# A graph and LSTM megakernel: the same jobs, listed in another order on every engine

## The edit

New lists and new banks.

The five job lists are replaced. The jobs, their instructions and their data are the same; the order on TensorE, ScalarE, VectorE, GpSimd and the DMA queue differs, and nearly every TensorE job has another PSUM bank. The semaphore counts that each job waits for are worked out from the lists. Of each list the beginning and the end are shown, of GpSimd's the whole.

```diff
 PE_ORDER = """
-    U0@0 U1@1 W@23 Z0@4 Z1@5 U2@6 Y0@7 Y1@0 U3@1 Z2@2 Z3@3 1: U0@4 0: P@5 Y3@6 H1@1 Y2@3 H0@0 H3@2 H2@7 E@51
-    L102@643 L100@027 L101@643 L103@027 1: U1@1 Z0@5 0: L200@643 L201@027 1: Z1@5 Y0@4 0: LN@1 1: U2@6 0: L210@3205
-    L211@1742 1: Y1@6 Z2@0 U3@3 Y2@5 0: L301@714 L300@206 1: Z3@3 2: U0@1 0: L311@5470 L310@2631 1: Y3@5 0:
...
-    L311@2416 2: SC@7 3: L310@0354 L321@2160 2: AB1@7 AB0@3 3: L320@5162 L400@043 L401@715 2: MW0@6 MW1@2 3:
-    L410@4017 2: O0@3 O2@5 O1@2 3: L411@4601 L420@7324 2: O3@6 3: L421@0175 N0@2 L430@6431 N1@0 L431@7526 N2@4 N3@3
-    GM0@1057 GM1 GM2 GX2 GX1 GX0 GX3 Q0@2 Q1@6 V1@4 V0@3 SC@5 AB1@0 AB0@1 MW1@7 MW0@2 O1@4 O0@6 O2@3 O3@5
+    U0@0 W@12 U1@3 Z0@4 U2@5 Y0@6 Z1@7 U3@0 Y1@1 H0@2 Z2@3 1: U0@4 0: Z3@7 H1@6 Y2@5 Y3@0 1: Z0@1 0: P@3 1: U2@2 0:
+    H2@7 1: Y0@4 0: H3@5 1: Z2@1 0: E@03 L100@672 L102@451 L101@672 1: Y2@4 2: U0@5 0: L103@103 2: Z0@6 0: L200@724
+    L201@510 LN@3 1: U1@6 0: L210@7241 L211@5032 1: Z1@7 0: L301@416 1: U3@5 Y1@0 0: L300@321 L311@4672 1: Z3@5 0:
...
+    L320@4152 2: O0@6 O2@0 3: L401@731 L400@452 2: O3@6 3: L411@3170 N1@4 L410@5263 L421@1704 N0@5 N2@2 L420@6170
+    L431@3456 L430@1702 GM0@4351 N3@7 GM1 GM2 GX1 GX3 GX2 GX0 Q1@0 Q0@2 V1@6 V0@7 SC@3 AB0@1 AB1@5 MW0@4 MW1@0 O1@6
+    O0@2 O2@7 O3@3
 """
 ACT_ORDER = """
-    CA0 CA1 CA2 CA3 X0 X1 W U0 X2 U1 X3 Z0 Z1 LW 1: X0 0: Y1 U2 Y0 U3 1: X1 0: Z3 Z2 1: U0 X2 0: H1 Y3 Y2 H0 H3 H2
...
-    TC321 R310 R321 g320 i320 f320 o320 TC320 g400 i400 g401 R320 i401 TC400 o400 o401 TC401 2: MW1 MW0 3: i410 g410
-    f410 o410 TC410 i411 g411 f411 2: F0 3: o411 i420 TC411 f420 2: F1 3: o420 g420 2: F2 3: TC420 g421 i421 f421
-    o421 2: F3 3: TC421 i430 g430 f430 o430 A0 TC430 g431 i431 f431 XH0 o431 TC431 A1 XH1 A2 XH2 XH3 GX2 GX1 GX0 GX3
-    Q0 Q1 V1 V0 SC MW1 MW0 F1 F0 F2
+    CA0 CA1 X0 CA3 CA2 X1 W U0 X2 X3 U1 Z0 1: X0 0: U2 Y0 Z1 LW U3 1: X1 0: Y1 H0 1: X2 U0 0: Z2 Z3 H1 Y2 Y3 1: Z0
...
+    g321 f321 o321 TC321 R321 g320 i320 f320 o320 2: F1 3: TC320 g401 o401 i401 i400 g400 R320 2: F0 3: TC401 o400
+    TC400 2: F2 3: i411 g411 f411 o411 TC411 i410 g410 f410 2: F3 3: TC410 i421 g421 f421 o410 o421 TC421 A1 i420
+    g420 f420 XH1 o420 TC420 A0 XH0 g431 i431 f431 i430 g430 f430 TC431 o430 o431 TC430 A2 XH2 XH3 GX1 GX3 GX2 GX0
+    Q1 Q0 V1 V0 SC MW0 MW1 F1 F0 F2
 """
 DVE_ORDER = """
-    CA0 CA1 CA2 CA3 U0 U1 W Z0 Z1 Y0 Y1 LW U2 U3 KEYS Z3 Z2 YL1 YL0 P Y3 H1 Y2 YL3 1: U0 0: YL2 H0 H3 H2 E C102 C100
-    C101 S102 S100 S101 C103 D100 D101 1: Z0 0: D102 S103 1: U1 0: EA C200 D103 S200 1: Z1 0: C201 D200 1: Y0 YL0 0:
-    S201 1: U2 0: D201 C210 S210 C211 1: Y1 Z2 0: S211 1: YL1 0: D210 D211 1: Y2 U3 YL2 0: C301 C300 S301 1: Z3 0:
...
-    2: MW1 MW0 3: R401 C410 D401 2: O0 3: S410 R410 2: VT0 O1 3: D410 2: VT1 3: C411 2: O2 VT2 O3 3: R411 S411 C420
-    D411 2: VT3 3: R420 C421 S420 N0 D420 ST0 S421 R421 C430 N1 D421 ST1 S430 C431 N2 S431 ST2 N3 ST3 A3 XL3 GX2 GX1
-    GX0 GX3 Q0 Q1 SCA SCB AB1 AB0 MW1 MW0 VT1 VT0 VT2 VT3 F3
+    CA0 CA1 CA3 CA2 U0 W Z0 U1 Y0 Z1 YL0 U2 Y1 LW U3 YL1 Z2 Z3 H0 1: U0 0: KEYS Y2 Y3 1: Z0 0: YL2 YL3 P H1 H2 1: Y0
+    U2 YL0 Z2 0: H3 E C100 C102 C101 1: Y2 0: S100 S101 1: YL2 0: D100 D101 2: U0 0: S102 C103 2: Z0 0: D102 S103 EA
+    C200 D103 S200 C201 D200 S201 D201 C210 1: U1 0: S210 D210 C211 1: Z1 0: S211 C301 D211 S301 1: Y1 0: D301 1: U3
...
+    R400 D401 S400 2: VT3 3: D400 C411 N1 S411 R411 D411 C410 ST1 C421 R410 S410 R421 D410 N0 S421 ST0 C420 D421 N2
+    S420 R420 D420 ST2 C431 C430 S431 S430 N3 ST3 A3 XL3 GX1 GX3 GX2 GX0 Q1 Q0 SCA SCB AB0 AB1 MW0 MW1 VT1 VT0 VT2
+    VT3 F3
 """
 POOL_ORDER = """
-    X0 X1 X2 X3 LW 1: X0 X1 X2 0: E 1: X3 2: X0 X1 X2 0: RS0 3: X0 0: RS1 RS2 2: X3 3: X1 0: RS3 G 3: X2 X3 0: RT2
-    RT3 RT0 RT1 1: RS2 RS0 RS1 RS3 G RT1 RT2 RT3 RT0 2: RS1 RS2 RS3 RS0 G RT0 RT1 RT2 RT3 3: RS0 RS1 XL0 RS2 XL1 RS3
-    XL2 RT1 RT0 RT2 RT3
+    X0 X1 X2 X3 1: X0 0: LW 1: X1 X2 2: X0 0: E 2: X2 1: X3 2: X1 0: RS0 2: X3 0: RS1 3: X0 0: RS2 3: X1 0: RS3 G 3:
+    X3 X2 0: RT2 RT0 RT3 RT1 1: RS2 RS0 RS1 RS3 G RT3 RT2 RT1 RT0 2: RS2 RS0 RS1 RS3 G RT1 RT0 RT2 RT3 3: RS1 RS0
+    XL1 XL0 RS2 XL2 RS3 RT1 RT0 RT2 RT3
 """
...
```

More of the change, by code:

```diff
@@ L76 @@
 PE_ORDER = """
-    U0@0 U1@1 W@23 Z0@4 Z1@5 U2@6 Y0@7 Y1@0 U3@1 Z2@2 Z3@3 1: U0@4 0: P@5 Y3@6 H1@1 Y2@3 H0@0 H3@2 H2@7 E@51
-    L102@643 L100@027 L101@643 L103@027 1: U1@1 Z0@5 0: L200@643 L201@027 1: Z1@5 Y0@4 0: LN@1 1: U2@6 0: L210@3205
-    L211@1742 1: Y1@6 Z2@0 U3@3 Y2@5 0: L301@714 L300@206 1: Z3@3 2: U0@1 0: L311@5470 L310@2631 1: Y3@5 0:
-    L321@4702 L320@6315 N0@4 L401@702 2: Z0@3 0: L400@165 2: U2@0 0: N1@7 N2@4 L411@2651 L410@7406 2: U1@2 0:
-    L421@5147 2: Z1@0 0: L420@3612 2: U3@5 0: L431@4073 L430@6125 1: H1@0 H0@4 H2@7 H3@3 2: Y0@1 0: N3@6 2: Z2@2 1:
@@ L82 @@
[L82 to L91, removed]
@@ new lines @@
+    L201@510 LN@3 1: U1@6 0: L210@7241 L211@5032 1: Z1@7 0: L301@416 1: U3@5 Y1@0 0: L300@321 L311@4672 1: Z3@5 0:
+    L310@3106 1: Y3@4 0: L321@7253 L320@1064 N0@2 2: U1@7 0: L400@531 L401@064 N1@2 N2@5 2: Z1@1 U2@3 0: L410@7642
+    L411@5013 2: U3@6 0: L420@7420 L421@5136 L430@7420 L431@1536 1: H0@4 H1@7 2: Y0@2 0: N3@0 1: H3@1 H2@5 2: Y1@3
+    Z2@6 Z3@4 1: L100@702 L102@156 L101@730 L103@215 L200@630 3: U1@7 0: GX3@1 GX0@5 1: L201@436 L210@0125 0: GX2@3
+    GX1@4 2: Y3@6 1: L211@1025 0: Q1@4 1: L301@371 3: Z1@6 0: V0@0 Q0@2 V1@5 1: L300@473 0: SC@1 1: L311@0256 3:
@@ new lines @@
+    U0@7 1: L310@4321 3: U3@0 0: AB0@5 AB1@6 2: Y2@3 1: L321@4216 0: MW1@5 1: L320@0427 0: MW0@1 3: Z0@6 1: L401@530
+    0: O3@4 O2@2 O0@7 1: L400@153 L411@0467 0: O1@5 3: U2@1 1: L410@2340 L421@6753 L420@2407 N2@6 N0@5 L431@3241
+    L430@6072 2: H0@3 1: N1@4 2: H1@1 1: N3@5 2: H3@0 H2@6 3: Y1@7 Y0@2 2: L100@435 L102@106 L103@473 L101@521 3:
+    Z2@0 2: L200@645 L201@213 1: GX3@7 GX0@4 GX1@6 3: Z3@1 1: GX2@5 2: L210@3216 L211@4731 1: Q1@2 V0@6 Q0@0 2:
+    L301@547 3: Y3@3 1: SC@1 2: L300@625 3: Y2@0 1: V1@4 2: L311@7265 1: AB1@1 AB0@3 2: L310@4627 1: MW1@5 MW0@0 2:
@@ new lines @@
+    L321@3146 1: O3@2 2: L320@7501 1: O2@3 O1@4 2: L401@625 L400@701 1: O0@3 2: L411@6524 L410@7103 L421@6452
+    L420@7103 N2@4 L431@6521 L430@7034 N0@6 N1@5 3: H1@2 2: N3@1 3: H2@0 H0@7 H3@3 L100@465 L101@120 L102@734
+    L103@651 L200@203 2: GX0@7 GX2@4 GX1@6 3: L201@520 2: GX3@3 3: L210@4652 L211@3104 2: Q0@6 Q1@5 3: L301@273 2:
+    V0@1 SC@0 V1@4 3: L300@625 L311@7314 2: AB1@2 AB0@0 3: L310@6734 2: MW1@1 MW0@5 3: L321@2607 2: O1@3 3:
+    L320@4152 2: O0@6 O2@0 3: L401@731 L400@452 2: O3@6 3: L411@3170 N1@4 L410@5263 L421@1704 N0@5 N2@2 L420@6170
@@ L95 @@
+    L431@3456 L430@1702 GM0@4351 N3@7 GM1 GM2 GX1 GX3 GX2 GX0 Q1@0 Q0@2 V1@6 V0@7 SC@3 AB0@1 AB1@5 MW0@4 MW1@0 O1@6
+    O0@2 O2@7 O3@3
 """
 ACT_ORDER = """
-    CA0 CA1 CA2 CA3 X0 X1 W U0 X2 U1 X3 Z0 Z1 LW 1: X0 0: Y1 U2 Y0 U3 1: X1 0: Z3 Z2 1: U0 X2 0: H1 Y3 Y2 H0 H3 H2
-    i102 g102 o102 i100 g100 o100 i101 g101 TC102 TC100 TC101 o101 i103 g103 R100 o103 R101 R102 1: U1 0: TC103 1:
-    X3 Z0 0: g200 i200 R103 o200 TC200 g201 i201 R200 1: Z1 0: TC201 LN 2: X0 1: Y0 0: o201 1: U2 0: g210 R201 f210
@@ L125 @@
-    f410 o410 TC410 i411 g411 f411 2: F0 3: o411 i420 TC411 f420 2: F1 3: o420 g420 2: F2 3: TC420 g421 i421 f421
-    o421 2: F3 3: TC421 i430 g430 f430 o430 A0 TC430 g431 i431 f431 XH0 o431 TC431 A1 XH1 A2 XH2 XH3 GX2 GX1 GX0 GX3
-    Q0 Q1 V1 V0 SC MW1 MW0 F1 F0 F2
+    CA0 CA1 X0 CA3 CA2 X1 W U0 X2 X3 U1 Z0 1: X0 0: U2 Y0 Z1 LW U3 1: X1 0: Y1 H0 1: X2 U0 0: Z2 Z3 H1 Y2 Y3 1: Z0
+    U2 2: X0 0: H2 1: Y0 0: H3 1: Z2 0: i100 g100 o100 i102 g102 o102 i101 g101 o101 TC100 TC101 1: Y2 0: R100 R101
@@ new lines @@
+    TC102 2: U0 X2 0: i103 g103 o103 R102 TC103 2: Z0 0: i200 g200 R103 o200 g201 TC200 i201 o201 R200 LN TC201 g210
+    i210 R201 f210 1: X3 0: o210 1: U1 0: TC210 i211 R210 g211 f211 o211 TC211 g301 i301 o301 R211 1: Z1 0: TC301 2:
+    X1 0: R301 1: U3 0: g300 i300 o300 1: Y1 0: TC300 g311 i311 f311 R300 o311 TC311 1: Z3 0: R311 i310 g310 f310
+    o310 TC310 1: Y3 0: R310 g321 i321 f321 o321 TC321 i320 g320 R321 f320 o320 TC320 R320 2: U1 0: i400 o400 g400
+    g401 o401 TC400 A0 i401 2: X3 Z1 0: TC401 3: X0 2: U2 0: g410 i410 f410 A1 o410 g411 i411 f411 TC410 o411 TC411
@@ new lines @@
+    A2 2: U3 3: X1 0: i420 g420 f420 o420 TC420 g421 i421 f421 o421 TC421 g430 i430 f430 o430 TC430 i431 g431 f431
+    o431 TC431 1: H0 H1 2: Y0 1: H3 0: A3 1: H2 2: Z2 Y1 1: i100 g100 o100 i102 TC100 g102 o102 R100 TC102 g101 o101
+    i101 g103 o103 TC101 R102 2: Z3 1: g200 i200 o200 R101 TC200 3: X3 0: GX3 1: R200 0: GX0 1: i103 g201 i201 TC103
+    o201 TC201 R103 g210 i210 R201 f210 3: U1 1: o210 0: GX2 GX1 1: TC210 R210 2: Y3 1: i211 g211 f211 o211 0: Q1 1:
+    TC211 g301 i301 o301 R211 0: V0 Q0 1: TC301 0: V1 3: Z1 1: R301 g300 i300 o300 TC300 g311 i311 f311 R300 o311 0:
@@ new lines @@
+    SC 1: TC311 3: X2 U0 1: g310 i310 f310 o310 R311 3: U3 1: TC310 R310 i321 g321 f321 o321 TC321 0: MW1 2: Y2 1:
```

(40 more changed lines are left out.)

22 lines of the change are left out of this document (19 added, 3 removed).

## What the kernel has to compute

```python
# x [16, 512, 128], adj [512, 512], all float32
h = relu(einsum('ts,bsh->bth', adj, x @ Wg0 + bg0))
h = relu(einsum('ts,bsh->bth', adj, h @ Wg1 + bg1))
for p in range(1, 5):                      # four LSTMs, over windows of p rows
    wins = h[:, :nw * p].reshape(B * nw, p, H)          # nw = T // p
    last = lstm_last(Wih[p-1], Whh[p-1], bih[p-1], bhh[p-1], wins)
    h = h.at[:, arange(nw) * p + (p - 1)].set(last)
x = layernorm(x + h)
Xq, Xv = x @ W_lin.T, x @ W_val.T          # attention over 256 edges, 4 heads
e = einsum('behd,hd->beh', leaky_relu(Xq[:, src] + Xq[:, dst], 0.2), a)
attn = segment_softmax(e + log(adj[src, dst] + 1e-8), src)
x = layernorm(x + segment_sum(attn * Xv[:, dst], src) @ W_out.T)
```

## The kernel as it stood

| what | value |
|---|---|
| time, median of 3 | 508.89 us (508.08 to 508.98) |
| the profiled execution | 505.43 us, its span 503.6 us |
| TensorE matmul busy (PE) | 453.4 us, 90% of the span |
| TensorE weight load busy (PEld) | 391.6 us, 78% |
| VectorE busy (DVE) | 383.8 us, 76% |
| ScalarE busy (ACT) | 355.6 us, 71% |
| GpSimd busy (POOL) | 93.2 us, 19% |
| chain that ended last | PE 55%, DVE 23%, ACT 11%, issue 5%, DMA 3%, POOL 2% |

### One profiled run, no edit

One profiled execution on the slowest core, in us unless ns is written; L12 is line 12 of the kernel. 1 busy time (PEld: TensorE's weight loads), 2 busy tenths in 40 slices (PEclk: granted clock), 3 DMA queues, 4 the chain that ended last, 5 costly groups with the idle time before them and its releaser, 6 DMA issues.

```text
span 503.6 us, 7621 instructions
## 1 busy us (share of the span) xinstructions
PE 453.4 (90%) x2524; PEld 391.6 (78%) x2524; DVE 383.8 (76%) x974; ACT 355.6 (71%) x733; POOL 93.2 (19%) x110
## 2 busy tenths in 40 slices
...
GB/s 236 194 53 46 1 21 107 21 22 3 71 55 0 43 66 0 1 0 2 80 109 43 21 85 0 1 2 104 106 57 70 0 1 0 3 145 24 0 0 83
DMA packets 29386, 23.64 MB, mean 47 GB/s; under 512 B 2546, under 2 KB 25460, under 8 KB 29092
## 3 DMA queue, kind: packets, MB, share of 16 engines
...
## 4 chain that ended last, share of the span: by engine, by line
PE 55%; DVE 23%; ACT 11%; issue 5%; DMA 3%; POOL 2%; SPq 0%; POOLq 0%; DVEq 0%; ACTq 0%
PE ps L1009 10%; PE ps L1011 10%; PE ps L1010 10%; PE ps L1065 6%; PE ps L1061 5%; PE ps L1062 5%; ACT gates L576 5%; DVE stats L851 3%; PE ps L1156 2%; PE ps L1201 1%; DVE mv L854 1%; DVE rec L843 1%; DMA x_in<-x 1%; DVE cell L804 1%; DMA res<-adjT 1%
## 5 line engine op out<-in xcount | busy, mean ns | idle before, releaser
L576 ACT ACTIVATE gates<-ps,lbias 128x256 f32<-128x256 f32 (+3 forms) x312 | 160.4, 573 | 28.3 <-PE ps L1065 26.3
L534 POOL TENSOR_TENSOR rstd<-rstd,half_c 128x4 f32<-128x4 f32 x32 | 35.1, 1098 | 293.5 <-DVE rstd L857 293.5
L1009 PE MATMUL ps<-h_t,wl_s 128*128 128x256 f32 (+3 forms) x240 | 81.4, 339 | 1.6 <-DVE h_t L912 1.4
L1010 PE MATMUL ps<-h_t,wl_s 128*128 128x256 f32 (+3 forms) x240 | 79.6, 332 | 0.0
L1011 PE MATMUL ps<-h_t,wl_s 128*128 128x256 f32 (+3 forms) x240 | 79.6, 331 | 0.0
L1061 PE MATMUL ps<-rec,wl_s 128*128 128x256 f32 (+3 forms) x192 | 59.0, 314 | 2.3 <-ACT rec L666 1.4
L654 ACT ACTIVATE gates<-cell 128x512 f32<-128x512 f32 (+2 forms) x88 | 45.2, 523 | 21.1 <-DVE cell L805 15.7
L1065 PE MATMUL ps<-rec,wl_s 128*128 128x256 f32 (+3 forms) x192 | 53.6, 320 | 6.8 <-DVE rec L843 6.7
L1062 PE MATMUL ps<-rec,wl_s 128*128 128x256 f32 (+3 forms) x192 | 58.7, 312 | 0.0
L1009 PEld LDWEIGHTS ps<-h_t,wl_s 128*128 128x128 f32 x240 | 45.7, 191 | 7.4 <-DVE h_t L912 1.9
L584 ACT ACTIVATE res<-res,shift,rstd 128x128 f32<-128x128 f32 x108 | 44.5, 489 | 8.5 <-POOL shift L539 8.5
...
## 6 DMA issues: line engine op xcount, KB each, us to landing
...
```

Of the source, the lines that this page charges most:

```text
L534: pool.tensor_tensor(r, r, half_c[:, 0:1].broadcast_to([128, G]), ALU.pow).then_inc(S[done], 1)
L576: act.activation(gates[:, s, g, 0:w], gate_bank(p, t, k, i, g)[:, 0:w], ACT.Tanh if g == GG else ACT.Sigmoid, bias=lbias[:, 0, p - 1, g:g ...
L1009: mm(o, l[HI], r[HI], start=start, stop=False)
L1010: mm(o, l[HI], r[LO], start=False, stop=False)
```

## Timing with the edit

Faster: a run takes 2.6% less time than it did.

| what | before | after |
|---|---|---|
| time, median | 508.94 us (508.08 to 509.00) | 495.34 us (493.52 to 498.42) |
| ratio | 1 | 0.9743 (95%: 0.9687 to 0.9799) |
| the profiled execution | 505.43 us, span 503.6 us | 498.42 us, span 495.5 us |
| TensorE matmul busy | 453.4 us | 457.3 us |
| VectorE, ScalarE busy | 383.8, 355.6 us | 380.2, 357.7 us |

The kernel is 13.6 us faster, 2.6%; the forecast was 503.0 us, between 495.5 and 510.5. The two profiled executions lie only 7.0 us apart: the one of before was 3.5 us under the median of its runs, the one of after the longest of its four. At a like mean granted clock of TensorE, 0.975, the profiled execution of before took 505.43 us and two of after 493.52 and 494.02, about 12 us less; most other executions of the old kernel had a clock of 0.960 to 0.967.

The account below looks back on a forecast made before the run. TensorE was taken to bound the kernel, so only its idle time could shrink: 2 us at the start, 3 in the middle and 1 at the end make 6, from 508.9 to about 503.0 us, range 495.5 to 510.5.

Parts of the forecast that it names:

- the 6 us of the sum: Whole kernel: 2 us at the start, 3 in iterations 1 to 3 and 1 at the end, from 508.9 to about 503 us.
- That only idle time can shrink: TensorE: matmuls are busy for 453.4 us of 503.6 and stay so; only its 50.2 us of idle time can shrink.
- The start at 2 us: Between 30 and 45 us: 2 of TensorE's 3.7 idle us won, with four graph jobs of iteration 1 ahead of E.
- That the edge keys belong later: At the start, VectorE, busy 14.24 of 15 us, does its edge keys later, behind the graph jobs; part of the 2 us.
- The middle at 3 us: From 250 to 440 us: graph and edge jobs spread more evenly between LSTM steps in iterations 1 to 3, 3 us won.
- The fifth that the forecast took: Share of TensorE's 15.0 idle us from 250 to 440 us taken as won: 3 us, net of new waits.
- The tail at 1 us: At the end, GpSimd does XL2 before the reciprocal root of chunk 3 and not behind it: about 1 us won.
- The rival, that in-order lists now hold jobs behind others that aren't ready: ScalarE and VectorE gates held up, above all at LSTM starts: 2 us more idle per iteration, 517 us; slower had chance 0.24.

Follow-up runs that it names:

- mixed kernels: Kernels with the first part of one kernel's lists, cut on every engine at one time, then all remaining jobs in the other's order; four were measured, 499.09 to 508.20 us.

## Afterwards

### Why the prediction was right in its direction and too small

**The main cause.** The forecast was faster, 503.0 us, with a range from 495.5 to 510.5; the measured 495.34 us lies just below it, and the gain of 13.6 us is more than twice the 6 us of the sum. The kernel became faster because TensorE, which bounds it, is idle for about 12 us less (50.3 to 38.1 us by the two traces), and the largest part of that lies ahead of the first LSTM step (7.6 to 2.2 us). With the new order of the start alone the kernel took 502.33 us against 508.88. With the old start under an otherwise new order it took 508.20, nothing under the old kernel; every later stage was as long as in the new kernel to within 0.5 us, and the first LSTM step came 9.8 us later, of which 1.5 us is a wait that neither kernel has. So what was lost at the start was not made good behind it.

**That only idle time can shrink, and that TensorE bounds the kernel: right, but for the clock.** Busy time didn't fall (453.4 us before, 457.3 after, for as many matmuls). But it isn't fixed: the forecast put the clock at nothing, and in the run with the old start the first 251 matmuls were busy for 56.2 us, in the new kernel for 53.6.

**The start at 2 us: the step that failed.** The forecast took 2 us of the 3.7 us of idle time between 30 and 45 us. Measured alone, the new start is worth 6.6 us. Three things were missed. First, nearly all of the 3.7 us went (0.1 is left), for waits that can be named. The first matmul of iteration 1's graph stage waited 2.84 us for a GpSimd split of its input, which stood behind the 5.67 us split of the LSTM weights; another matmul waited 1.2 us for an operand that stood behind the same weights on ScalarE and VectorE. The new lists put both ahead. With only the two GpSimd jobs put back in the old order, the new kernel took 501.50 us (499.70 to 505.07), 6.2 more, with one wait of 5.2 us at that place. Second, the forecast looked at 15 us of a start of 57: the very first graph matmul waited 2.1 us for its input, and 0.7 in the new kernel, where ScalarE casts that input before the rest of the adjacency matrix. Third, the clock: behind the wait of 2.84 us the old kernel's window of 30 to 45 us has a granted clock of 0.89, TensorE stepping between its levels of 2.4 and 1.2 GHz, and the new kernel's has 1.00. The six matmuls behind that wait took 2.7 us, and six at the higher level take 1.4, which makes 1.3 us. The Trainium skill (TensorE: Matmul & The Clock Gate, Part 1) says that the throttled clock is the default and activity releases it; the rows agree in that the lower level follows the idle stretch.

**That the edge keys belong later: right, and not for the reason given.** The edge keys are VectorE's work ahead of the edge sort, and they were expected to free a busy VectorE. What they leave is GpSimd's way: one cast of them, 128 x 128, took 218 ns with GpSimd idle, 2,721 ns in the old place beside the weight split, and 4,540 ns where that split began just before it. Moving the GpSimd split alone in the old kernel gave 509.63 us against 508.41 beside it: TensorE's next job then waited 3.9 us for the keys. That the keys moved alone would win nothing either is likely, as the first wait would stay, but wasn't run.

**The middle at 3 us: the size right, the place only in part.** With the new order up to the end of iteration 1's LSTM the kernel took 501.88 us, and with all of the new order but the tail 499.09. The 2.8 us between are iterations 2 and 3; by the 95% intervals of the two runs that is not clear of noise, but the traces agree. Iteration 2's LSTM takes 102.2 to 106.2 us in the old order, over four traces, and 98.9 to 100.2 in the new, over four; its waits for ScalarE's splits of the hidden state, 4.8 us in the old kernel, are gone. Iteration 3's takes 100.1 to 101.1 us in the old order and 100.6 to 103.3 in the new, so nothing is won there. The fifth that the forecast took had no reason of its own, and that it fits is in part luck. No run isolates a job in these iterations.

**The tail at 1 us: right in kind, too small.** With the old order from the last LSTM steps on, the new kernel took 499.09 us, 3.7 more by the medians; from the end of the last LSTM step the new tail takes 44.4 to 44.5 us, the old 46.8 to 47.1, about 2.5 us by the traces. The forecast priced the low-part split on GpSimd behind the last root (XL2, 1.3 us). It left out the matmuls that need this split, eight of the ten that took 2.57 us behind it: they left the chain too. From the root to the next stage the chain is 1.6 us shorter for both together. The other 1.0 us lies where the forecast expected nothing, between 440 and 460 us, as VectorE was full there: in the new order one chunk's sum and norm are done on VectorE behind the last LSTM step, and not two.

**The rival, that in-order lists now hold jobs behind others that aren't ready:** it shows in small pieces. Idle time in iteration 0's LSTM rose from 0.6 to 1.7 us, 1.2 of it a matmul of the graph stage that waits for ScalarE, which has gates to do first. In iterations 2 and 3 two waits for VectorE's attention weights took 5.8 us, where the old kernel had one of 2.2, and iteration 3's LSTM has a granted clock of 0.95 and not 0.98.

The new PSUM banks came together with the new order, and no run changes them alone. Along the chain of mixed kernels the differences are 7.0 us for the start and iterations 0 and 1, 2.8 for iterations 2 and 3, and 3.7 for the tail. That they add up to the whole is by construction and proves nothing; by the runs' 95% intervals each is uncertain by about 3 us.
